# Row maxima of attention scores: two PSUM banks to one VectorE maximum

## The edit

The score tiles are made in pairs, both banks at once, and one `tensor_reduce` reads both banks and writes two columns of maxima. The two semaphores count pairs, and a pair waits for the pair before it. The 8 pairs of a quarter are given to units 0 to 5 anew; no tile is left for the next unit's start any more.

```diff
-SCORE_TILES = {0: (0, 1), 1: (2, 3, 4), 2: (5, 6, 7), 3: (8, 9, 10), 4: (11, 12, 13), 5: (14, 15)}
-N_SCORE = HQ * NT
-SCORES_WITH_V = 3
+SCORE_PAIRS = {0: (0,), 1: (1,), 2: (2, 3), 3: (4,), 4: (5,), 5: (6, 7)}
+N_SCORE = HQ * NT // 2
+SCORES_WITH_V = 2
...
-        def max_of(n, q, tile):
+        def max_of(n, q, pair):
             dve.wait_ge(scs_full, n + 1)
-            i, t = divmod(tile, NT)
-            dve.tensor_reduce(rowmax[:, t, q * HQ + i:q * HQ + i + 1], scs[:, tile % 2, :], AX_X, ALU.max
+            i, t = divmod(2 * pair, NT)
+            dve.tensor_reduce(rowmax[:, t:t + 2, q * HQ + i:q * HQ + i + 1], scs[:, :, :], AX_X, ALU.max
                               ).then_inc(scs_free, 1)
...
-                for tile in tiles[:1]:
-                    max_of(sn + tile, (q + 1) % NQ, tile)
+                for pair in pairs[:1]:
+                    max_of(sn + pair, (q + 1) % NQ, pair)
                 if unit % 2 == 0 and unit >= 4:
                     norm(b, unit // 2 - 2)
-                for tile in tiles[1:2]:
-                    max_of(sn + tile, (q + 1) % NQ, tile)
+                for pair in pairs[1:]:
+                    max_of(sn + pair, (q + 1) % NQ, pair)
...
-                for tile in tiles[2:]:
-                    max_of(sn + tile, (q + 1) % NQ, tile)
...
-        def scores(n, q, tile):
-            if not (isinstance(n, int) and n < 2):
-                pe.wait_ge(scs_free, n - 1)
-            i, t = divmod(tile, NT)
-            pe.matmul(scs[:, tile % 2, :], qs[q % 2][0:3 * HD, i, t * P:(t + 1) * P],
-                      ks[q % 2][0:3 * HD, i, :], start=True, stop=True).then_inc(scs_full, 1)
+        def scores(n, q, pair):
+            if not (isinstance(n, int) and n == 0):
+                pe.wait_ge(scs_free, n)
+            for tile in (2 * pair, 2 * pair + 1):
+                i, t = divmod(tile, NT)
+                last = pe.matmul(scs[:, tile % 2, :], qs[q % 2][0:3 * HD, i, t * P:(t + 1) * P],
+                                 ks[q % 2][0:3 * HD, i, :], start=True, stop=True)
+            last.then_inc(scs_full, 1)
...
-                for tile in tiles[2:]:
-                    scores(sn + tile, nq, tile)
...
-                for tile in tiles[:1]:
-                    scores(sn + tile, nq, tile)
+                for pair in pairs[:1]:
+                    scores(sn + pair, nq, pair)
...
-                for tile in tiles[1:2]:
-                    scores(sn + tile, nq, tile)
+                for pair in pairs[1:]:
+                    scores(sn + pair, nq, pair)
                 if unit >= 1:
                     product(b, unit - 1)
```

More of the change, by code:

```diff
@@ L1031, in body @@
                 n = b * UN + unit
-                tiles = SCORE_TILES.get(u, ()) if q < 3 or has_next else ()
+                pairs = SCORE_PAIRS.get(u, ()) if q < 3 or has_next else ()
                 sn = (b * NQ + q + 1) * N_SCORE
-                for tile in tiles[:1]:
-                    max_of(sn + tile, (q + 1) % NQ, tile)
+                for pair in pairs[:1]:
+                    max_of(sn + pair, (q + 1) % NQ, pair)
                 if unit % 2 == 0 and unit >= 4:
                     norm(b, unit // 2 - 2)
-                for tile in tiles[1:2]:
-                    max_of(sn + tile, (q + 1) % NQ, tile)
+                for pair in pairs[1:]:
+                    max_of(sn + pair, (q + 1) % NQ, pair)
                 if ("M", (q + 1) % NQ) in JOBS[has_next][unit]:
@@ L1362, in body @@
             uses = body_uses(b, has_next)
-            tiles, nq, sn = (), 0, 0
             for unit in range(UN):
@@ L1395, in body @@
                 nb = b if q < 3 else b + 1
-                if u in (0, 3) and tiles:
+                if u in (0, 3) and pairs:
                     pe.wait_ge(stack_in[nq % 2][u // 3], nb * 192 + 96 * (nq // 2) + 96)
-                for tile in tiles[:1]:
-                    scores(sn + tile, nq, tile)
+                for pair in pairs[:1]:
+                    scores(sn + pair, nq, pair)
                 for job in JOBS[has_next][unit]:
```

## The program it belongs to

```python
mods = (silu(c) @ ada_w + ada_b)[:, None, :]
m0, m1, m2, m3, m4, m5 = jnp.split(mods, 6, axis=-1)
y = layer_norm(x) * (1.0 + m1) + m0
q, k, v = heads(y @ qkv_w + qkv_b)
scores = einsum('bhqd,bhkd->bhqk', q, k) / sqrt(36)
x = x + m2 * (einsum('bhqk,bhkd->bhqd', softmax(scores), v) @ out_w + out_b)
y = layer_norm(x) * (1.0 + m4) + m3
x = x + m5 * (gelu(y @ w1 + b1) @ w2 + b2)
```

## Baseline

| | before |
|---|---|
| time, median of 3 | 2403.59 us (2400.38 to 2409.96) |
| span of the profiled execution | 2390.3 us |
| TensorE matmul (PE) busy | 2213.0 us, 93% |
| VectorE (DVE) busy | 1213.3 us, 51% |
| ScalarE (ACT) busy | 1091.9 us, 46% |
| GpSimd (POOL) busy | 556.7 us, 23% |
| attention, about | up to 1430 us |

### Its profile

The page is one execution under the profiler, slowest core; times in us unless marked ns, Lnnn a source line. Parts: engine busy times, 40 slices in busy tenths (PEclk is TensorE's granted clock), DMA queues, the critical chain, the costliest instruction groups (busy, mean ns, idle before and its releaser), DMA issues.

```text
span 2390.3 us, 35570 instructions
## 1 busy us (share of the span) xinstructions
PE 2213.0 (93%) x12220; PEld 1837.7 (77%) x12220; DVE 1213.3 (51%) x2004; ACT 1091.9 (46%) x1467; POOL 556.7 (23%) x416
## 2 busy tenths in 40 slices
PE   5879989989899899898998889999999999999998
PEld 2457867767777678677776568898989898989897
DVE  3477588586675875876767752322222222221211
ACT  2167476476574774764756743322232323232321
POOL 0033334234333343343333420110101010101010
PEclk8999999999999999999999669999999999999999
DMA  8423323333242323223324311110101010101010
GB/s 263 130 77 121 105 91 104 98 102 105 80 125 82 104 95 122 93 84 109 102 91 141 93 62 60 50 61 11 59 10 59 10 59 10 59 10 59 11 39 20
DMA packets 117975, 189.33 MB, mean 79 GB/s; under 512 B 33402, under 2 KB 33402, under 8 KB 117164
## 3 DMA queue, kind: packets, MB, share of 16 engines
q1 hardware_dynamic: 117812, 187.30, 24.3%
HBM read 129.99 MB, written 56.74 MB: 78 GB/s over the span
## 4 chain that ended last, share of the span: by engine, by line
PE 65%; issue 17%; DVE 7%; POOL 5%; ACT 3%; SPq 1%; DMA 1%; POOLq 0%; DVEq 0%; ACTq 0%
PE mm L1199 25%; PE pv L1499 9%; PE pv L1332 6%; PE scs L1502 5%; PE sct L1502 5%; PE scs L1246 3%; PE sct L1381 3%; PE pv L1343 2%; PE mm L1228 2%; POOL e_lo L637 2%; DVE xt L879 1%; DVE rowmax L907 1%; POOL pv_lo L645 1%; PE mm L1450 1%; POOL xt L661 1%
## 5 line engine op out<-in xcount | busy, mean ns | idle before, releaser
L1123 DVE TENSOR_TENSOR h_lo<-g_f,h_hi 128x512 fp32r<-128x512 f32 x144 | 106.0, 736 | 680.8 <-ACT h_hi L847 680.8
L844 ACT ACTIVATE g_f<-mm,b_sb 128x512 f32<-128x512 f32 x144 | 99.2, 689 | 674.2 <-PE mm L1199 674.1
L907 DVE TENSOR_REDUCE rowmax<-scs 128x1 f32<-128x512 f32 x512 | 340.1, 684 | 101.6 <-PE scs L1246 100.6
L1045 DVE TENSOR_TENSOR e_lo<-e_f,e_hi 128x1024 fp32r<-128x1024 f32 (+1 forms) x256 | 321.9, 1257 | 80.1 <-ACT e_hi L798 80.1
L787 ACT ACTIVATE e_f<-sct 128x1024 f32<-128x1024 f32 x256 | 261.4, 1021 | 149.9 <-PE sct L1381 149.2
L645 POOL TENSOR_TENSOR pv_lo<-pv_f,pv_hi 73x512 fp32r<-73x512 f32 x128 | 170.5, 1332 | 552.7 <-ACT pv_hi L752 552.7
L1199 PE MATMUL mm<-z_hi,w_hi 128*128 128x512 f32 x720 | 283.0, 393 | 7.1 <-DVE z_lo L1024 6.5
L1199 PE MATMUL mm<-z_lo,w_hi 128*128 128x512 f32 x720 | 281.9, 391 | 0.0
L1499 PE MATMUL pv<-w_piece,h_hi 128*128 128x256 f32 x1024 | 280.6, 281 | 0.4 <-DVE h_lo L1123 0.4
L798 ACT ACTIVATE e_hi<-e_f 128x1024 fp32r<-128x1024 f32 x256 | 270.8, 1058 | 7.1
L1246 PE MATMUL scs<-ks,qs 108*128 108x512 f32 x512 | 211.8, 441 | 55.2 <-DVE rowmax L907 55.2
(11 more groups left out here) (152 smaller groups left out, 4839.9 us busy)
## 6 DMA issues: line engine op xcount, KB each, us to landing
qk_scr<-dense SPq DMA_DIRECT2D x72, 512.0 KB, 2.8
qs<-qk_scr SPq DMA_DIRECT2D x192, 144.0 KB
ks<-qk_scr SPq DMA_DIRECT2D x192, 144.0 KB
xt<-in_x SPq DMA_DIRECT2D x64, 288.0 KB, 3.8
x<-xt SPq DMA_DIRECT2D x32, 288.0 KB, 2.2
raw_b<-in_w SPq DMA_DIRECT2D x8, 1152.0 KB, 5.3
xn<-x SPq DMA_DIRECT2D x32, 288.0 KB, 5.8
xr<-x SPq DMA_DIRECT2D x32, 288.0 KB, 5.5
```

What stands on the lines that cost most here:

```text
L907: dve.tensor_reduce(rowmax[:, t, q * HQ + i:q * HQ + i + 1], scs[:, tile % 2, :], AX_X, ALU.max).then_inc(scs_free, 1)
L1045: dve.tensor_tensor(e_lo[:, unit % 2, cols], e_f[:, unit % 2, cols], f32(e_hi[:, unit % 2, cols]), ALU.subtract).then_inc(elo_done, 1)
```

## Forecast, written ahead of the run

TensorE was taken as nearly always busy in attention, with 55.2 us of score-bank waits the most to win. A batch losing 3.6 us instead of 5.5 gains 2 us in each of 8, some 15 us: 2391 us, between 2374 and 2410.

## Timing with the edit

Run time went up by 1.8%.

The changed kernel takes 2444.80 us (median of 4 runs, 2438.88 to 2449.26), beside 2405.82 us for the kernel before (now 4 runs): a ratio of 1.018, interval 1.0156 to 1.0204, some 43 us slower (the medians differ by 39 us, the profiled spans by 47). The profiled execution's span is 2437.0 us, against 2390.3. The MLP behind is the same; the loss is in attention, whose last unit starts at 1436.1 us, against 1388.9.

The account below looks back on a forecast made before the run.

Parts of the forecast that it names:

- so that their waits go: Four of the six units keep one pair only, needed one unit later, so their waits for score banks vanish.
- a projection hide the first of two pairs' maxima: Units 2 and 5 hold two pairs; a projection between them hides the maximum, except in two units of a batch.
- The waits in the sum: Waits for score banks: a batch loses 3.6 us where it lost 5.5 us, so 2 us gained in each of 8.
- The allowance of 0.3 us in each quarter: Between unit 2's second pair and unit 3's pair lie about 1.6 us, just enough; 0.3 us allowed in each quarter.
- The two places of the first kind: Fifth unit of the first quarter, second of the second: no projection hides the maximum, about 1.4 and 1.0 us lost.
- The loss of alternation: Banks no longer alternate: the next pair waits for the whole maximum, starting about 0.1 us after the matmuls and taking 1.2.
- The relief of VectorE: Half as many maxima, about 1.2 us for one where two took 1.28: VectorE relieved by some 20 us, worth little alone.
- The way to a slower kernel that was named: VectorE late to pairs at three places of every quarter, 0.9 us each: waits 84 us in place of 55, 2432 us.

## Afterwards

### Why the prediction was wrong

The forecast was 2391 us, a little faster; it became 2444.80 us, 1.8% slower (interval 1.56 to 2.04%). A batch is one of the 8 sequences, and its attention has 32 units, numbered from 0, in four quarters of 8. The runs part the difference to the kernel before in three:

| part | how measured | share | us, about |
|---|---|---|---|
| new order of tiles in the units | new order, one maximum for each bank, no collision in unit 28: 2387.86 us, ratio 0.9946 | -0.5% | -13 |
| one maximum over two banks | two-bank maximum in that kernel: 2407.07 us, ratio 1.0026 | +0.8% | +19 |
| collision of VectorE with GpSimd in unit 28 | the changed kernel: ratio 1.018 | +1.5% | +37 |

- **The main cause, which the prediction did not have: one error term of the exponentials (`e_lo`) on VectorE, caught behind GpSimd once in a batch, in unit 28.** In six of seven batches it starts 40 to 70 ns behind the first of three GpSimd operations in a row and takes 4.9 us where it takes 1.22. The maximum behind it comes late, and TensorE waits 3.8 us more for the score banks; in the third batch it then has a granted clock of 0.59 over the next 6.9 us. A batch takes 169.35 us, and 162.88 in the one of seven that escaped. With the normalisation put behind that `e_lo`, so that it starts 0.4 us earlier, and nothing else changed, the kernel took 2407.07 us: 37 of the 43 us came back. With one of GpSimd's operations moved away it took 2411.81 us, `e_lo` 2.33 us or 1.22. With one maximum for each bank the collision stayed (4.77 us or more in every batch) and the kernel took 2426.32 us.
- **The step that failed: "so that their waits go", counted as gain without asking what starts earlier once they are gone.** The waits themselves went: units 3, 11 and 28, which keep one pair in the new order, had 3.0 us of them in a batch, and have none now. But the 1.3 us that TensorE waited in unit 28 had held back the product that GpSimd's operations wait for. Without that wait, and with one score tile less, unit 28 became 2.07 us shorter; GpSimd's row starts 4.2 us into it where it started at 6.0 to 7.0, and `e_lo` only moved from 4.8 to 4.2. So GpSimd came just ahead of `e_lo`. The gain was given back one unit later, and more. There, in unit 29, the prediction had a projection hide the first of two pairs' maxima at no cost; the wait is 4.4 us where the collision comes, and 0.6 to 0.7 where it doesn't.
- **What stands behind the collision.** Measured is that this VectorE operation with two SBUF operands doesn't proceed while those of GpSimd run, and the reverse (GpSimd's first operation takes 2.38 or 1.94 us where it starts while `e_lo` runs, and 1.29 otherwise). The Trainium skill, page "SBUF — State Buffer", section "Who interferes with whom", states that the two engines share a pair of SBUF ports, that a VectorE instruction with two SBUF inputs contends with a GpSimd one that reads SBUF, and that the order of issue decides which one blocks. The traces agree but for the last few ns of the recorded starts: `e_lo` went first when it started ahead (1.21 us) and also when it started 8 ns behind (1.22 us), and waited from 36 ns behind on (2.33 us, or 4.9 behind the whole row). They go further in one thing: in the third batch VectorE did not come in when the first GpSimd operation ended, at 592.40 us, but only after the third, at 595.01. That it is the port was not tried apart.
- **The waits in the sum were mis-sized.** The prediction let a batch lose 3.6 us to waits for banks, where it put 5.5 before. It was 6.0 before: 42.6 us were divided by 7.7 batches, but the 1150 us hold 7.1 of them, of 162.25 us each. Without the collision of unit 28 and with two-bank maxima a batch lost 5.5, so 0.5 us was gained, not 2: 2.2 us in unit 5 (not 1.4), 1.8 in unit 10 (not 1.0), 0.2 in unit 12, and 0.7 in each of units 26 and 29, where a projection was thought to hide the maximum. The allowance of 0.3 us in each quarter for the pair of its unit 3 was not needed: no wait shows there. The two places of the first kind were rightly picked, the sizes not: the sum began VectorE's maximum 0.1 us behind the matmuls, while on VectorE it stands behind the `e_lo` of the unit before and error terms of projections, and began 0.9 us (unit 5) and 1.3 us (unit 10) behind them in the third batch. In unit 26 that `e_lo` is itself one held by GpSimd (2.49 us for 512 elements, 0.69 when nothing holds it).
- **The loss of alternation was seen, and too small.** That "the next pair can't start until the whole maximum is done" is what happens, and it costs 0.8%. A batch lost 6.0 us to waits for banks in the kernel before, 4.1 in the new order with one maximum for each bank, and 5.5 with one for both: the width of the maximum took back 1.4 of the 1.9 us that the order had saved, and in time more than all of it.
- **The relief of VectorE was right, and no gain in time shows for it:** 312.7 us of maxima where there were 340.1, on an engine that is busy for half of the span.
- **The way to a slower kernel that was named** (VectorE late at three places of every quarter, 0.9 us each, 2432 us) had the right engine and the wrong shape: it was late at one place of a batch, by 3.8 us.

### What to carry to other kernels

Before counting a wait as won, ask what that wait kept apart: whatever stood behind it now starts earlier, and two engines may meet in front of the very operation for which the busiest one waits. Here they were a VectorE operation with two SBUF operands and GpSimd operations in a row, which met in many units of the kernel before too, with no wait for a bank above 1.6 us. In a profile look for one instruction that takes a multiple of what others of its shape take (here 4.9 for 1.22 us), and put the other engine's timeline beside it. The mean of the page's group hid it, as the group mixes two shapes: it fell from 1257 to 1201 ns. By shape, first in the kernel before, then in the changed one, the mean of the large ones rose:

```profile
L1045 DVE TENSOR_TENSOR e_lo<-e_f,e_hi 128x512 fp32r<-128x512 f32 x128 | 162.0, 1265 | 80.1 <-ACT e_hi L798 80.1
L1045 DVE TENSOR_TENSOR e_lo<-e_f,e_hi 128x1024 fp32r<-128x1024 f32 x128 | 159.9, 1250 | 0.0
```

```profile
L1045 DVE TENSOR_TENSOR e_lo<-e_f,e_hi 128x1024 fp32r<-128x1024 f32 x128 | 183.7, 1435 | 4.1 <-ACT e_hi L798 4.1
L1045 DVE TENSOR_TENSOR e_lo<-e_f,e_hi 128x512 fp32r<-128x512 f32 x128 | 123.7, 966 | 102.7 <-ACT e_hi L798 102.6
```

And in this kernel, where TensorE sets the time, two banks that alternate were worth more (0.8%) than a cheaper reduction over both.

### What was not expected of the hardware

A VectorE operation that came second was not served between GpSimd's operations: behind one it took 2.33 us, behind three 4.93, each time ending 1.08 us after the last. It reads as busy throughout, so no view of waits names GpSimd. Which engine wins is decided within some 30 ns of the recorded starts: in all six traces `e_lo` ran at once, and GpSimd's operation was the longer one, when it started up to 8 ns behind; 31 ns or more behind, it waited.
